# Register loads behind gate-up, a buffer for K's rotary step, norms ahead of the router, and token loads on SyncE

### What does this kernel compute?

```python
h = _layernorm(x) * (1 + ca) + sa
qkv = h @ qkv_w.T + qkv_b                 # 16 heads of 16
q, k = _apply_rope(q), _apply_rope(k)
attn = softmax(q @ k.T * 16 ** -0.5)
x = x + ga * ((attn @ v) @ proj_w.T + proj_b)
h = _layernorm(x) * (1 + cb) + sb
scores = sigmoid(h @ gate_kernel)         # 16 experts
# of 4 groups the best 2 (by the sum of their two best scores), then the best 4 experts
g, u = h @ w_gate[e], h @ w_up[e]         # 256 -> 128, for each chosen expert e
y = sum(topk_weight * ((silu(g) * u) @ w_down[e])) * 2.5
shared = (silu(h @ sw_gate) * (h @ sw_up)) @ sw_down
x = x + gb * (y + shared)
```

### What does the change do?

Five things are done. TensorE loads the two weight registers of the next routed step behind the gate-up matmuls of the present slot, and no longer in front of the gate-up that uses them. The rotary step of Q writes to a part of `pt`, and that of K alone keeps `on`; so K no longer waits for GpSimd to be done with Q's, while the third exponential of the first group now waits for GpSimd. The norm calls of VectorE that stood behind the router in a slot (`late`) now stand in front of it. The loads of `hin` are issued by SyncE, at the head of the slot, and no longer by ScalarE. And slots are dealt anew: the statistics, rows, turns and split of the first layer norm, the router's later parts, scatters and gathers come one to three slots later; the evacuation of the projection now waits for the split; the product of the base for the last sequence goes to another buffer and no longer waits for the router.

```diff
-LN1_STATS, LN1_ROWS, LN1_TURN, LN1_SPLIT = 9, 10, (10, 11), 12
+LN1_STATS, LN1_ROWS, LN1_TURN, LN1_SPLIT = 10, 11, (12, 13), 14
@@ def router_slots(b):
-    return (4, 5, 8, 9, 10, 10, 11, 12) if b < NB else (3, 4, 4, 4, 5, 5, 6, 6)
+    return (4, 5, 8, 9, 11, 11, 12, 13) if b < NB else (3, 4, 4, 5, 7, 7, 8, 9)
@@ def base_slots(b):
-    return (6, 8) if b < NB else (7, 8)
+    return 6, 8
@@
-        rope_a, rope_b = (on[:, 0, :], on[:, 1, :]), nrm[:, :]
+        rope_a, rope_b = ((pt[:, 0, 2, :], pt[:, 0, 3, :]), (on[:, 0, :], on[:, 1, :])), nrm[:, :]
+        base_tmp = [tmp[:, :, :], pt[:, 1, 0, :].rearrange("p (t c) -> p t c", t=2)]
@@ SyncE
+            def load_tokens(r):
+                p, s = divmod(r, PAIR_STEPS)
+                if r >= PAIR_STEPS * NPAIR or s < HIN:
+                    return
+                sp.wait_ge(s_tt, r - HIN + 1)
+                scattered(sp, p)
+                src = hs[p % 2].rearrange("(s t p) c -> s p t c", p=P, t=2)[s]
+                sp.dma_start(hin[r % HIN][:, :, :], src).then_inc(s_hin[r % HIN], 16)
@@ SyncE, at the head of each slot
+                    turned = routed_next(b, e)
+                    if turned is not None:
+                        load_tokens(turned + HIN)
@@ GpSimd
-                    scatters = {11: range(0, 8), 12: range(8, 16), 13: range(16, 24), 15: range(24, GATHERS)}
+                    scatters = {12: range(0, 8), 13: range(8, 16), 14: range(16, 24), 15: range(24, GATHERS)}
                     if b == NB:
-                        scatters = {6: range(GATHERS)}
+                        scatters = {8: range(GATHERS)}
                 if b % 2 and b >= 5:
-                    gathered = {4: [0], 5: [1], 10: [2, 3], 11: [4, 5], 12: [6, 7], 13: [8], 14: [9], 15: [10]}
+                    gathered = {8: [0], 9: [1], 10: [2, 3], 11: [4, 5], 12: [6, 7], 13: [8], 14: [9], 15: [10]}
                 if b % 2 == 0 and b >= 6:
-                    gathered = {e: [11 + e] for e in range(6)}
+                    gathered = {8: [11], 9: [12, 13], 10: [14], 11: [15, 16]}
@@ ScalarE
+                    if j == 2 and g == 0 and b + 1 < NB:
+                        act.wait_ge(s_pp, PART_STEPS * (b + 1) + 4)
@@ ScalarE, proj_evac
                 act.wait_ge(s_pj, 2 * b + c + 1)
+                if b + 2 < NB:
+                    act.wait_ge(s_hs1, 4 * (b + 2) + 4)
@@ ScalarE, iteration
-                        load_tokens(turned + HIN)
...
+                    if e == V_SLOT + 1 and more:
+                        part_copies(b + 1, 1, 0)
+                    if e == V_SLOT + 2 and more:
+                        part_copies(b + 1, 1, 1)
                     for g in gs[1:2]:
                         exp_group(b, g)
...
-                    if e == V_SLOT + 1 and more:
-                        part_copies(b + 1, 1, 0)
-                        part_copies(b + 1, 1, 1)
@@ TensorE
+            def columns_of(b, e):
+                n, (_, k) = STEP[b, e], step_at(b, e)
+                p, s = divmod(k, PAIR_STEPS)
+                pe.wait_ge(s_rp, ROUTE_OPS * p + EXPERTS_KNOWN)
+                weights_at[n] = [pe.value_load(te[0:1, p % 2, 2 * s + t:2 * s + t + 1], min_val=2 * WSLOT,
+                                               max_val=(SLOTS - 1) * WSLOT) for t in range(2)]
@@ TensorE, gate_up
-                    p, s = divmod(k, PAIR_STEPS)
-                    pe.wait_ge(s_rp, ROUTE_OPS * p + EXPERTS_KNOWN)
-                    weights_at[n] = [pe.value_load(te[0:1, p % 2, 2 * s + t:2 * s + t + 1], min_val=2 * WSLOT,
-                                                   max_val=(SLOTS - 1) * WSLOT) for t in range(2)]
                     pe.wait_ge(s_te, k + 1)
@@ TensorE, iteration
                     if step:
                         gate_up(b, e)
+                    if following is not None:
+                        columns_of(*position_behind(b, e))
@@ VectorE, rope
-                        dve.wait_ge(s_pp, PART_STEPS * n + 3 + r)
+                        if later(n):
+                            dve.wait_ge(s_pj, 2 * (n - 1))
+                            dve.wait_ge(s_pp, PART_STEPS * n)
                     elif later(n):
-                        dve.wait_ge(s_pj, 2 * (n - 1))
-                    dve.scalar_tensor_tensor(rope_a[r], S[2 * t], b0, c0[:, :], ALU.add,
+                        dve.wait_ge(s_fo, steps_of_folds * n - FOLD_STEPS)
+                    dve.scalar_tensor_tensor(turned_to[r], S[2 * t], b0, c0[:, :], ALU.add,
@@ VectorE, iteration
+                    for quad in late:
+                        norm(b, quad)
                     if 1 <= b <= NB and e == router_a:
                         group_scores(b - 1)
                     if 1 <= b <= NB and e == router_b:
                         group_ranks(b - 1)
                         pick_experts(b - 1)
...
-                    for quad in late:
-                        norm(b, quad)
...
-                        if e == LN1_SPLIT:
-                            dve.wait_ge(s_v, 2 * b + 4)
-                            split_h1(b + 2)
...
                     if e == TAIL and attends:
                         norm(b, Q4 - 1)
+                    if e == LN1_SPLIT and b + 2 < NB:
+                        dve.wait_ge(s_v, 2 * b + 4)
+                        split_h1(b + 2)
```

More of the change, by code:

```diff
@@ L137, in position_before, with position_behind @@
     return (b, e - 1) if e else (b - 1, POS - 1)
+def position_behind(b, e):
+    return (b, e + 1) if e + 1 < POS else (b + 1, 0)
 def step_before(b, e):
@@ L597, in remainders @@
                     pool.wait_ge(s_pa, k + 1)
-                    dst = rope_a[r] if which == 0 else parts[:, 2, r, :]
-                    pool.tensor_tensor(dst, rope_a[r], parts[:, which, r, :], ALU.subtract).then_inc(s_pp, 1)
+                    dst = rope_a[t][r] if which == 0 else parts[:, 2, r, :]
+                    pool.tensor_tensor(dst, rope_a[t][r], parts[:, which, r, :], ALU.subtract).then_inc(s_pp, 1)
             def rstd(n, s_ln, ve, r, s_r):
@@ L767, in tokens_out @@
                 act.activation(hT[r % 2][:, :, :].rearrange("p c n -> p (c n)"), T[:, :], ACT.Copy).then_inc(s_te, 1)
[L769 to L777, removed]
             def inner_out(b, e):
@@ L843, in part_copies @@
                         act.wait_ge(s_prow[1 - t], 32 * (n + t))
-                    act.activation(parts[:, which, r, :], rope_a[r], ACT.Copy).then_inc(s_pa, 1)
+                    act.activation(parts[:, which, r, :], rope_a[t][r], ACT.Copy).then_inc(s_pa, 1)
             def proj_evac(b, c):
                 act.wait_ge(s_pj, 2 * b + c + 1)
+                if b + 2 < NB:
+                    act.wait_ge(s_hs1, 4 * (b + 2) + 4)
                 act.activation(hf[:, c, :], S[2 + c], ACT.Identity, scale=mod(b, GA + c),
@@ L883, in iteration @@
                         inner_out(*inner)
-                    if turned is not None:
-                        if b < NB:
-                            tokens_out(turned)
-                        load_tokens(turned + HIN)
+                    if turned is not None and b < NB:
+                        tokens_out(turned)
                     if result is not None and not on_vector(b, e):
@@ L1321, in base @@
                 dve.wait_ge(s_y, STEP[f + 1, SHARED_POS[2 * half + 1]] + 1)
-                if half == 0 and f:
-                    dve.wait_ge(s_rt, RT_STEPS * (f if f < NB - 1 else NB))
+                room = base_tmp[f == NB - 1]
+                if half == 0 and f and f < NB - 1:
+                    dve.wait_ge(s_rt, RT_STEPS * f)
                     if f >= 2:
-                        dve.wait_ge(s_rp, ROUTE_OPS * (f // 2 if f < NB - 1 else NPAIR))
+                        dve.wait_ge(s_rp, ROUTE_OPS * (f // 2))
+                if half == 0 and f == NB - 1:
+                    dve.wait_ge(s_pv, GRP * NB)
                 dve.wait_ge(s_half, 16 * f + 16)
@@ L1330, in base @@
                     dve.wait_ge(s_bs, k)
-                dve.tensor_tensor(tmp[:, :, :], y2, gate_half[:, :].unsqueeze(1).broadcast_to([P, 2, C]),
+                dve.tensor_tensor(room, y2, gate_half[:, :].unsqueeze(1).broadcast_to([P, 2, C]),
                                   ALU.mult).then_inc(s_bs, 1)
@@ L1334, in base @@
                 x1 = xa[:, 2 * half:2 * half + 2, :]
-                dve.tensor_tensor(x1, x1, tmp[:, :, :], ALU.add).then_inc(s_bs, 1)
+                dve.tensor_tensor(x1, x1, room, ALU.add).then_inc(s_bs, 1)
             def maximum(b, k):
@@ L1440, in rope @@
                 b0, b1 = qkb_s[:, 2 * t:2 * t + 1], qkb_s[:, 2 * t + 1:2 * t + 2]
+                turned_to = rope_a[t]
                 k = 6 * t
@@ L1459, in rope @@
                     dve.wait_ge(s_rope, ROPE_STEPS * n + k + 2)
-                    dve.tensor_tensor(rope_a[r], rope_a[r], rope_b, op).then_inc(s_rope, 1)
+                    dve.tensor_tensor(turned_to[r], turned_to[r], rope_b, op).then_inc(s_rope, 1)
                     k += 3
```

### What did one profiled run look like?

One profiled execution on the slowest core, in us unless ns is written; L12 is line 12 of the kernel. 1 busy time (PEld: TensorE's weight loads), 2 busy tenths in 40 slices (PEclk: granted clock), 3 DMA queues, 4 the chain that ended last, 5 costly groups with the idle time before them and its releaser, 6 DMA issues. The chain is left out here.

```text
span 2632.9 us, 34209 instructions
## 1 busy us (share of the span) xinstructions
PE 2116.5 (80%) x10096; PEld 1172.9 (45%) x10112; DVE 1535.5 (58%) x3213; ACT 1364.2 (52%) x2419; POOL 1096.0 (42%) x964
## 2 busy tenths in 40 slices
PE   4678886888988788898888888898888888796880
PEld 3224232454554445454454445445454545455660
DVE  5536575647574755656565755647575655736442
ACT  1465664565556556565556556565656555551110
POOL 1012015102526624374426624275434724717575
PEclk8588897999989899999989999898999989998995
DMA  3655424252626345262724535272624526324553
GB/s 103 163 114 192 75 59 121 77 118 65 174 65 146 105 109 154 83 167 70 179 69 133 129 91 172 69 175 60 158 98 127 132 65 183 97 79 131 169 161 92
DMA packets 229405, 311.23 MB, mean 118 GB/s; under 512 B 28512, under 2 KB 205024, under 8 KB 222320
## 3 DMA queue, kind: packets, MB, share of 16 engines
q1 hardware_dynamic: 95856, 137.03, 21.0%
q10 hardware_dynamic: 100096, 96.49, 12.5%
q0 software_dynamic: 33280, 75.53, 10.8%
HBM read 169.95 MB, written 138.48 MB: 117 GB/s over the span
## 5 line engine op out<-in xcount | busy, mean ns | idle before, releaser
L821 ACT ACTIVATE pt<-S 128x512 f32<-128x512 f32 x1024 | 550.6, 601 | 206.3 <-PE S L1105 198.0
L810 ACT ACTIVATE pt<-S 128x1024 bf16<-128x1024 f32 x384 | 385.6, 1026 | 154.2 <-PE S L1081 116.3
L958 PE MATMUL GU<-w_s,hT 128*128 x1376 | 374.4, 419 | 103.6 <-issue 86.9
L1081 PE MATMUL S<-ks,qs 96*128 96x512 bf16 x1024 | 332.4, 434 | 146.7 <-DVE mx L1341 59.5
L1105 PE MATMUL S<-qs,ks 98*128 98x512 bf16 x1024 | 323.8, 393 | 76.2 <-DVE on L1460 47.5
L1295 DVE SCALAR_TENSOR_TENSOR ff<-ff,GU 128x256 f32<-128x256 f32 x234 | 98.1, 419 | 455.7 <-ACT ff L760 455.1
L1356 DVE TENSOR_TENSOR pt<-pt 128x2048 bf16<-128x2048 bf16 (+3 forms) x384 | 351.4, 915 | 9.3
L958 PEld LDWEIGHTS GU<-w_s,hT 128*128 128x128 f32 x1376 | 270.6, 206 | 192.0 <-issue 156.6
L628 POOL DMA_INDIRECT hs<-rows,idx x256 | 251.8, 983 | 187.5 <-DVE idx L1590 97.3
L1117 PE MATMUL S<-pt,v_s 128*32 128x512 f32 x2048 | 287.0, 629 | 37.6 <-DVE nrm L1392 37.6
L760 ACT ACTIVATE ff<-GU 128x256 f32<-128x256 f32 x234 | 89.6, 383 | 393.7 <-PE GU L958 393.7
(11 more groups left out here) (182 smaller groups left out, 3130.4 us busy)
## 6 DMA issues: line engine op xcount, KB each, us to landing
ys<-yst ACTq DMA_DIRECT2D x192, 256.0 KB
hin<-hs ACTq DMA_DIRECT2D x176, 256.0 KB
part_rows<-parts SPq DMA_DIRECT2D x64, 384.0 KB, 2.7
qs<-part_rows SPq DMA_DIRECT2D x192, 128.0 KB
ks<-part_rows SPq DMA_DIRECT2D x192, 128.0 KB
hs<-yst SPq DMA_DIRECT2D x8, 1536.0 KB, 13.5
xl<-x SPq DMA_DIRECT2D x16, 512.0 KB, 5.1
xa<-x SPq DMA_DIRECT2D x16, 512.0 KB, 3.8
```

The source lines that it names most:

```text
L810: act.activation(tiles_b[e % 2][:, 2 * j:2 * j + 2, :], S4[:, lo:lo + 2, :], ACT.Copy).then_inc(s_ra, 1)
L821: act.activation(pt[:, g % 2, j, :], S[s % 3], ACT.Exp, scale=SM_SCALE).then_inc(s_ex, 1)
L958: mm = pe.matmul(gate_ups[gate_up_bank(n)][:, t * C:(t + 1) * C], tokens[t][c], w_s[:, bass.ds(weights_at[n][t] + c * C, C)], start=(c == ...
L1081: mm = pe.matmul(banks[j], qs[0:ROWS, h, q * P:(q + 1) * P], ks[0:ROWS, h, :], start=True, stop=True)
```

### What were the times without the change?

| | before |
|---|---|
| median of 3 runs | 2638.02 us (2634.65 to 2639.12) |
| the profiled execution, and its span | 2634.74 us, 2632.9 us |
| PE busy | 2116.5 us, 80% |
| DVE busy | 1535.5 us, 58% |
| ACT busy | 1364.2 us, 52% |
| POOL busy | 1096.0 us, 42% |
| mean granted TensorE clock | 0.907 |

### Faster or slower?

The kernel now needs 4.9% less time.

The changed kernel takes 2506.32 us (median of 4 runs, 2503.21 to 2514.21) against 2636.34 us before, measured with it (4 runs, 2634.55 to 2639.12). The ratio is 0.951, with a 95% interval of 0.9486 to 0.9535: 130 us less. The profiled span is 2503.6 us, 129.3 less than before.

The account below looks back on a forecast made before the run. The prediction took TensorE to set the pace, with its idle time as what can be won. Terms 55 + 17 + 38 + 15 - 14 - 6 - 15 = 90 us gave 2548 us, range 2500 to 2602.

Parts of the forecast that it names:

- TensorE sets the pace: Four iterations: TensorE busy 510.65 of 600 us, VectorE 375.81, ScalarE 349.94; its 15% of idle time can be won.
- The register loads: Ahead of gate-up: moving both loads behind its matmuls removes most issue gaps, 55 us, plus 17 us without attention.
- The 17 us: Stretch without attention: about 0.45 us goes from each of 39 steps between hT ready and gate-up.
- The term for the iterations with attention: Gate-up gaps, 86.9 us over 119: most goes, part comes back as waiting in slots 0 to 5; 55 us counted.
- The discount for slots 0 to 5: In slots 0 to 5 reductions set the pace, so part of the gate-up gain returns as waiting; no separate size.
- The wait of the first scores of slot 8 for K's rotary step: First scores wait 47.5 us over 15 iterations, K for GpSimd 63.0; a buffer of its own gains 38 us.
- The norms ahead of the router: Times-V waits 37.6 us for the norm; the new order should give 15 us.
- The three costs: Counted against the gains: the split 14 us, the last router 6 us, late token loads 15 us.
- the split: Between the last norm and the projection's evacuation: costs about 1 us in each of 14 iterations.
- The last router's scatters: Last router, two slots later: its scatters may hold up the last pair by some 6 us.
- tokens that SyncE loads: Token loads sometimes come late in SyncE's queue, costing 15 us in all.
- the strongest way to the slower side: SyncE's token loads about 10 us late in 13 iterations: 130 us replaces 15, about 2663 us; slower 0.09.

### Why was the prediction right, and where its sum was off?

The prediction was 2548 us, in a range of 2500 to 2602, and faster; the kernel took 2506.32 us, 42 us less than that and near the lower end. It had 90 us of net gain where 130 came. The main cause was named: the two register loads that stood ahead of each routed step's gate-up. Moved alone in the kernel before, they bring 119 us (2634.38 to 2515.2 us, ratio 0.955); and the change with only them put back takes 2612.3 us, 26 less than before, so they carry about 104 of the change's 130 us. All else in the change adds only 9 us to the loads alone (2515.2 to 2506.32). In what follows a slot is one of the 16 parts of an iteration, with one feed-forward step in it; slot times and clocks are means of iterations 4 to 14 of the profiled executions. Point by point:

- That TensorE sets the pace, and that its idle time is what can be won, held. It was busy for 510.65 of 600 us before, and each of its waits that was taken away alone shortened the kernel.
- The register loads were put at 55 us with attention and 17 in the stretch without it, 72 together, and measured 119. The mechanism was right. The 17 us came: with the loads moved alone, the 39 steps without attention gained 16.4 us. The term for the iterations with attention was too small: 55 us stood where the profiled executions gained about 111. There are two reasons. The gap that the profile shows ahead of gate-up (0.42 us in slot 12) is less than the loads cost (0.66 us, 7.84 to 7.18 us a slot); ends of matmuls are modelled in the profile, and the starts lie 0.58 us further apart. And the gaps came with stretches at the lower clock: in slots 0 and 1 the mean granted clock rose from 0.83 and 0.89 to 0.91 and 0.99 with the loads moved alone, and these two slots gained 3.4 us for two loads. The discount for slots 0 to 5, where reductions were thought to set the pace, was not borne out for slots 0 to 2; slot 3 did gain nothing, and slot 4, which has no such load, grew by 0.6 us.
- The wait of the first scores of slot 8 for K's rotary step was put at 38 us, and the buffer alone brings 52 (2581.95 us). The wait was 3.35 us in each iteration; slot 8 fell by 4.7 in the mean, as its clock rose from 0.89 to 1.00. The Trainium skill, "TensorE: Matmul & The Clock Gate", section "HAM oscillation — how this bites in real kernels", tells how waits between bursts of matmuls send the array back to half rate, so that the next burst starts slow. The trace agrees in the main: before, slots 8 and 9 held a wait of 3.35 and one of 2.61 us and stood at 0.89 and 0.87 of the clock, and after, without those waits, at 0.99 and 1.00. But the fall did not come each time: in two of eleven iterations slot 8 kept the full clock behind the same wait.
- The norms ahead of the router were put at 15 us; the norm of slot 9 alone brings 17 (2617.73 us). The near match is in part luck: 32 us gained in iterations 4 to 15 stand against 9 lost before them.
- The three costs were far smaller than forecast. Slots 14 and 15, with the split (a VectorE step of the first norm) in front of the projection's evacuation, take 12.3 us, 12.9 before and 12.2 with the register loads moved alone, so the split costs about 0.1 us there and not 1. The last router's scatters hold the last pair for 0.91 us, not 6. TensorE waits 1.8 us in all for tokens that SyncE loads, not 15, and the strongest way to the slower side, tokens 10 us late in each iteration, did not open.
- One cost was not seen: that the gathers and scatters dealt to later slots leave GpSimd behind when the second norm of the next iteration needs its root. VectorE waits 170.2 us for it in all, and slot 1 grew from 8.9 to 21.7 us. With the root replaced by a line through the variance on VectorE the kernel takes 2431.6 us, about 75 less; with only the gathers put back to their old slots it takes 2462.8 us, about 44 less. That is the main place where the rest of the gain went: the three parts alone bring 119 + 52 + 17 = 188 us, the whole change 130.

So 72 + 38 + 15 = 125 us of gains stood where 188 were measured one by one, and 35 us of costs where some 58 (188 less 130, as if parts added up) to 75 (with the root replaced) came, of another kind. Parts do not quite add up here: the loads alone bring 119 us and all else without them 26, which makes 145, and together they bring 130. The two errors lie on opposite sides, and the time came out within the range by help of that: it was luck in part.

What is not settled: 27 us were gained before iteration 4, where only nine token steps run, and there the register loads alone gain 5 us, the rotary buffer alone 2, and the norm alone loses 9. With the register loads put back in the changed kernel 15 of the 27 us are still gained there, so a good part belongs to the other parts or to the dealing of slots; which one was not tried. That ScalarE issues no token loads any more was not tried alone either.

### What carries over to other kernels?

A register load on the engine that sets the pace belongs behind a long batch of its own work, a step ahead of its use; price it by the distance of starts with and without it, and not by the idle time that the profile prints. When work of a helper engine is dealt to other slots, look at what small result stands behind it in the same queue and who needs it next: here a root of four values in each partition stood behind 32 scatters or behind late gathers, and with it computed elsewhere the kernel took 75 us less. And price a wait of some us on TensorE with the lower clock that often follows it.

### What did the runs show of the hardware?

- One wait of TensorE can cost more than its length. 3.35 us taken away gave 4.7 us in the mean, and 3.1 in the two iterations in which the clock had stayed full; and in slot 1 after the change a wait of 18.64 us is followed by a gate-up of 3.52 us at a granted clock of 0.50, which takes 1.89 at full clock.
- A GpSimd queue of indirect scatters moves at 1.27 us each (0.97 and 0.30 of issue), 41 us for 32, and a product of 1.04 us behind it waits for all.
- VectorE's folds (the steps that halve a row to find its maximum) were slower while GpSimd computed. The four folds of slot 1, timeline before, in iteration 9, where GpSimd was idle in that slot, and in iteration 10, where it weighed gathers for 6.74 us:

```profile
1327.32 2.72 DVE L1356 TENSOR_TENSOR pt<-pt 128x2048 bf16<-128x2048 bf16 x4
...
1475.19 5.68 DVE L1356 TENSOR_TENSOR pt<-pt 128x2048 bf16<-128x2048 bf16 x4
```

The Trainium skill, "SBUF — State Buffer", section "Who interferes with whom", has it that a VectorE instruction with two inputs in SBUF and a GpSimd instruction that reads SBUF take one shared port pair by turns, each for its whole length. The trace agrees: 2.72 against 5.68 us, and one of GpSimd's additions in that stretch takes 2.14 us in place of 1.27. By this reading it is what moving the gathers out of slots 4 and 5 had bought: slot 5 took 7.75 us with them gone, and 10.14 with them put back alone. Even so the kernel with them put back is faster by 44 us, since slot 1 takes 15.2 us there and 21.7 in the changed kernel.
